# Graph network on one core: a fifth on-chip column, node numbers in group order, interleaved ranking and bf16 parts

**Profiler page.** One profiled execution on the slowest core, in us unless ns is written; L12 is line 12 of the kernel. 1 busy time (PEld: TensorE's weight loads), 2 busy tenths in 40 slices (PEclk: granted clock), 3 DMA queues, 4 the chain that ended last, 5 costly groups with the idle time before them and its releaser, 6 DMA issues.

```text
span 13977.8 us, 350673 instructions
## 1 busy us (share of the span) xinstructions
PE 9661.8 (69%) x80168; PEld 9189.3 (66%) x80169; DVE 9550.7 (68%) x37878; ACT 4247.1 (30%) x12450; POOL 10040.1 (72%) x10294
## 2 busy tenths in 40 slices
PE   0000002777757777678787799999677777899999
PEld 0000002777757777677777699999566665899999
DVE  7881003777768877777776566666888888666666
ACT  1000000000000000000000466666577775566665
POOL 3777775777767777677777677777477776777776
PEclk9995556888878888788888555555788887555555
DMA  0110112333322222111111111111111111111111
GB/s 24 26 26 25 26 26 43 46 47 46 46 38 42 42 42 43 34 30 26 26 27 27 26 27 27 27 27 27 22 30 30 30 30 26 30 27 26 27 27 27
DMA packets 973490, 436.40 MB, mean 31 GB/s; under 512 B 731615, under 2 KB 819807, under 8 KB 972418
## 3 DMA queue, kind: packets, MB, share of 16 engines
q0 software_dynamic: 329280, 316.62, 13.6%
q10 hardware_dynamic: 520512, 70.69, 3.0%
q1 hardware_dynamic: 123522, 47.30, 1.4%
HBM read 382.81 MB, written 44.50 MB: 31 GB/s over the span
## 4 chain that ended last, share of the span: by engine, by line
PE 40%; POOL 23%; issue 15%; DVE 9%; DVEq 5%; ACT 5%; DMA 2%; ACTq 1%; POOLq 0%; SPq 0%
POOL area L561 13%; PE bank L1868 12%; POOL packed L539 10%; PE bank L1944 8%; PE bank L1936 7%; PE bank L1846 5%; PE bank L1927 4%; DVEq L420 3%; DMA area<-table,idx 2%; PE bank L1918 2%; PE bank L2029 1%; ACT OHT L1624 1%; ACT ZR L1615 1%; DVE area L608 1%; ACT ZR L1618 1%
## 5 line engine op out<-in xcount | busy, mean ns | idle before, releaser
L561 POOL DMA_INDIRECT area<-table,idx x8722 | 8506.5, 975 | 3190.8 <-issue 2419.4
L1868 PE MATMUL bank<-area,OHT 128*128 128x192 bf16 x14700 | 1957.8, 260 | 800.8 <-DVE OHT L904 797.9
L539 POOL DMA_INDIRECT packed<-area,slab_pos x1568 | 1533.4, 978 | 682.9 <-issue 495.4
L1671 ACT ACTIVATE OHB<-bank,const 128x512 bf16<-128x512 f32 x150 | 103.0, 687 | 6152.0 <-PE bank L1856 4878.6
L1868 PEld LDWEIGHTS bank<-area,OHT 128*128 128x128 bf16 x14700 | 1412.6, 110 | 835.2 <-DVE OHT L904 807.4
L1846 PE MATMUL bank<-area,OH 128*128 x9984 | 1616.8, 292 | 433.5 <-DVE ACC L974 354.9
L1868 PE MATMUL bank<-area,V 128*128 128x192 bf16 x14112 | 1875.8, 259 | 0.0
L1846 PEld LDWEIGHTS bank<-area,OH 128*128 128x128 f32 x9984 | 1457.4, 212 | 492.2 <-issue 478.9
L874 DVE TENSOR_SCALAR OH<-const,DL,W 128x128 f32<-128x128 f32 x4992 | 1570.5, 364 | 307.8 <-SPq L510 232.9
L1944 PE MATMUL bank<-ZR,OH 128*128 128x65 f32 x7040 | 1690.8, 419 | 62.4 <-DVE ZR L1180 61.9
L1944 PEld LDWEIGHTS bank<-ZR,OH 128*128 128x128 f32 x7040 | 1604.5, 333 | 91.6 <-issue 67.0
(11 more groups left out here) (318 smaller groups left out, 16018.7 us busy)
## 6 DMA issues: line engine op xcount, KB each, us to landing
area<-table,idx POOLq DMA_INDIRECT x8722, 2.5
area<-packed ACTq DMA_DIRECT2D x440, 64.0 KB
area<-packed ACTq DMA_DIRECT2D x832, 32.0 KB
area<-in_payload SPq DMA_DIRECT2D x98, 256.0 KB
packed<-area,slab_pos POOLq DMA_INDIRECT x1568
SRC<-area ACTq DMA_DIRECT2D x800, 1.0 KB
table<-area SPq DMA_DIRECT2D x6, 1690.0 KB, 5.4
idx<-SRC SPq DMA_DIRECT2D x588, 8.0 KB
```

The source lines that it names most:

```text
L539: pool.indirect_dma_start(out=packed_rows, out_offset=bass.IndirectOffsetOnAxis(ap=slab_pos[:, h, c:c + 1], axis=0), in_=slab[:, h, c, :], ...
L561: pool.indirect_dma_start(out=(GA if kind == ATT else G)[:, slot * 2 * BODY + 2 * q + c, :], out_offset=None, in_=table, in_offset=bass.In ...
L1868: o = pe.matmul(ps_rows[c // 2][:, c % 2 * 3 * D:(c % 2 + 1) * 3 * D], tile_hot(tile)[:, c * P:(c + 1) * P], table_parts[:, tile, :, :].re ...
```

**Starting point.**

| | before |
|---|---|
| time, median of 3 | 13983.65 us |
| profiled execution, its own time | 13979.62 us |
| its span | 13977.8 us |
| busy: GpSimd, TensorE, VectorE, ScalarE | 10040.1, 9661.8, 9550.7, 4247.1 us |
| first scatter; last scatter; first gather | 169.17; 2215.87; 2300.64 us |
| gathers of the convolution passes | 2300.64 to 4063.58, 4129.12 to 5872.53, 5960.83 to 7720.67 us |
| gathers of attention, MLP, attention | 7794.84 to 9781.17, 9929.72 to 11827.54, 11904.65 to 13913.23 us |
| second convolution pass, 4400 to 5400 us: gathers; VectorE idle until TensorE's sums came | 790; 77.1 us |
| ranking of the first placement on VectorE | 72.80 to 164.34 us |
| granted TensorE clock, mean: convolution passes | 0.83 to 0.87 of full |
| the same: attention passes | 0.50 to 0.51 (1.2 GHz) |

**Task.**

```
h = relu(layernorm(x))
x = x + gcn(h)        # 3 hyperbolic layers, each: agg[dst] += edge_weight * table[src]
x = x + attention(h, edge_attr_16)   # softmax over the edges of a dst, slope 0.01
x = x + mlp(h, edge_attr_8)          # relu(W1 [x[src], x[dst], e]) W2, summed by dst
x = x + attention(h)                 # softmax over the edges of a dst, slope 0.2
```

**Modification.**

- Ranking takes the buckets in pairs, with two sets of PSUM buffers, and waits only for the instruction that it needs. The schedule tables are made after two placements rather than ahead of the first.
- A table of first item numbers (`FIRST_OF`) and `to_groups` are gone. ScalarE's queue loads 32 columns of `packed` an iteration with one DMA, and VectorE makes the source numbers from them in group order (`sources`). Unpacking runs 2 iterations ahead instead of 5. The first table goes to DRAM straight from `ACC`.
- Convolution passes make 5 of the 32 columns on chip instead of 4: one-hot matrices are 640 wide, 6 buffers instead of 8, five tiles an item instead of four (`TILES_C`); `take_rows` has a third, half-wide reduction and comes at item 11 instead of 13.
- VectorE loads its words once a convolution iteration; the row numbers to wait for are taken from the same words (`words_and_quads`) instead of a second load.
- In attention the node's score and shift go to the edges as three bf16 parts each: the transposed one-hot matrices are bf16, four matmuls have 6 bf16 columns instead of 2 f32 ones, VectorE splits the shift (two more instructions an item) and adds the parts (a reduction more).

```diff
-AHEAD = 5
-ON_CHIP = 4
+AHEAD = 2
+ON_CHIP = 5
-SLOTS = 8
+SLOTS = 6
+TILES_C = 5
...
+        def words_and_quads(eng, i):
+
+            first = LAG - 1
+            words = [None] * first + values(eng, sched[0:1, ds(i * BODY + first, BODY + 2)], BODY + 2, TOP)
+            return words, [words[LAG + 4 * k] for k in range(BODY // 4 + 1)]
...
-            if u % 4 == 2 or (u == 0 and isinstance(i, int)):
-                eng.wait_ge(rows_here, (quad[(u + 2) // 4 if u else 0] & 1023) + (ROWS_BEFORE[n] + 1))
+            if u % 4 == 1 or (u == 0 and isinstance(i, int)):
+                eng.wait_ge(rows_here, (quad[(u + 3) // 4] & 1023) + (ROWS_BEFORE[n] + 1))
...
-                            for c in range(2):
+                            for c in range(1 if kind == GCN and q == fetched(n) - 1 else 2):
...
+                def ranks_of(bins_at):
...
+                    for c in each:
+                        own.wait(back)
+                        own.count(v.tensor_scalar(ps_mask[c], bucket[:, here], one[c], None, ALU.is_equal))
+                    for c in each:
+                        own.wait(back)
+                        own.count(v.tensor_tensor_scan(ps_scan[c], ones[:, 0:1].to_broadcast(width), ps_mask[c],
+                                                       carry[c], ALU.mult, ALU.add))
...
+                with v.Fori(0, NB // 2) as b:
+                    own.n = b * 10 + at0
+                    ranks_of([b * 2, b * 2 + 1])
...
-                    for tile in range(u * TILES_A_STEP, min((u + 1) * TILES_A_STEP, T)):
+                    for tile in range(u * TILES_C, min((u + 1) * TILES_C, T)):
                         need(v, tile_used, j + max(tile - SLOTS + 1, 0))
                         v.tensor_scalar(tile_hot(tile), code, float(tile), None, ALU.is_equal).then_inc(tile_ready, 1)
...
-                    if on_chip and u == 13:
+                    if on_chip and u == 11:
                         take_rows(i)
...
-                            words = items_of(v, WORD_OF, i, LAG, TOP)
+                            if kind == GCN:
+                                words, body.quad = words_and_quads(v, i)
+                            else:
+                                words = items_of(v, i, LAG, TOP)
                             body.t, body.cols = Tiles(words, 10), Slots(words)
-                            if kind != MLP:
-                                body.quad = quads_of(v, i)
...
+            def sources(j):
+
+                v.wait_ge(group_in, j * 16 + 16)
+                need(v, src_made, j)
+                words = group_rows[:, :, SRC_AT].bitcast(I32)
+                own.count(v.tensor_scalar(itmp[:, 0, :], words, P - 1, None, ALU.bitwise_and))
+                own.count(v.tensor_scalar(itmp[:, 1, :], words, 7, None, ALU.logical_shift_right))
+                own.wait()
+                v.scalar_tensor_tensor(SRC[:, ds(j * (2 * BODY), 2 * BODY)], itmp[:, 0, :], float(TP), itmp[:, 1, :],
+                                       ALU.mult, ALU.add).then_inc(src_made, 1)
...
-                        o = pe.matmul(ps_e[r % 2][:, 2 * c:2 * c + 2], OHT_A[:, r % 2, c, :], pair[:, r, :], start=True, stop=True)
+                        o = pe.matmul(ps_e[r % 2][:, 6 * c:6 * c + 6], OHT_A[:, r % 4, c, :], upper6[:, r, 1:7, 1], start=True, stop=True)
```

More of the change, by code:

```diff
@@ L75 @@
 LN_EPS = 1e-5
-assert 7 * KC <= CA * NA + 2 * NG + BODY * 2 * D8 + COLS * ROW and RING_A * 2 * BODY * ROW <= COLS * ROW + 2 * TP * D + TP * ROW
+assert RING_A * 2 * BODY * ROW <= COLS * ROW + 2 * TP * D + TP * ROW
 assert STEPS_N % 2 == 1 and KC % (2 * BODY) == 0 and NCH % RING == 1
@@ L82 @@
 assert max(PLACED) * 2 * SLAB <= 512 and sum(PLACED) * 2 * SLAB == KC and KC % (2 * SLAB) == 0
-assert NS * P >= N_EDGES and P * SCHED >= NG + BODY and P * SCHED >= NGR + 2 * BODY
+assert NS * P >= N_EDGES and P * SCHED >= NG + BODY and NCH == ITER - 3
 C_ID, C_TRI, C_IOTA, C_ONE, C_BIN, C_GRP = 0, P, 2 * P, 3 * P, 4 * P, 4 * P + NB
@@ L109, in __init__, with wait @@
         self.eng, self.sem, self.n = eng, sem, 0
-    def wait(self):
-        need(self.eng, self.sem, self.n)
+    def wait(self, back=0):
+        need(self.eng, self.sem, self.n - back)
     def count(self, instruction):
@@ L228, in build @@
         EL = sb("EL", [P, 8, CA])
-        pair = sb("pair", [P, 8, 2])
+        words6 = sb("words6", [P, 8, 7])
+        upper6 = words6[:, :, :].rearrange("p r k -> p (r k)").bitcast(BF16).rearrange("p (r k h) -> p r k h", k=7, h=2)
+        both = sb("both", [P, 2, CA, 2])
+        er4 = sb("er4", [P, TP, 4])
+        er3 = sb("er3", [P, TP, 3], BF16)
         E8S = sb("E8S", [P, 8, P], BF16)
@@ L294, in build @@
         ps_ty = [bank[6], bank[1]]
-        ps_code = bank[4]
+        ps_code = [bank[4][:, c * P:(c + 1) * P] for c in range(4)] + [bank[1][:, 0:P]]
         ps_rows = [bank[2], bank[3], bank[7], bank[0]]
@@ L346, in build @@
         tile_ready, tile_used = sem("tile_ready"), sem("tile_used")
-        taken = [sem(f"taken{k}") for k in range(ON_CHIP // 2)]
+        taken = [sem(f"taken{k}") for k in range(3)]
         GCN, ATT, MLP = "gcn", "att", "mlp"
@@ L507, in rows_of @@
                         for q in range(BODY // 2 * h, end):
+                            if PLAN[n][0] == GCN and q == end - 1 and h == 1:
+                                sp.wait_ge(gathered[LANDS[n]][q], i * 16 + (landed(n) // 2 + 16))
+                                continue
                             sp.wait_ge(gathered[LANDS[n]][q], i * 32 + (landed(n) + 32))
@@ L512, in rows_of @@
                             indices(i + 1, h)
+                    if PLAN[n][0] == GCN:
+                        sp.wait_ge(taken[2], i + (n * NCH + 1))
+                        sp.sem_inc(rows_here, 1)
                     for q in range(fetched(n), BODY):
@@ L581, in _, with upper @@
             own = Own(v, dve_done)
+            def upper(word):
+                return word.bitcast(BF16)[:, 1:2]
             asked = [0]
@@ L710, in _ @@
[L710 to L715, removed]
-            c1 = 0
-            for units in PLACED:
+            c1 = 0
@@ new lines, in _ @@
+            for j, units in enumerate(PLACED):
+                if j == TABLES_AT:
+                    item_counts(9, cum_a)
+                    item_words(groups_a, cum_a, 9, NGA - 1, sched_ai[:, :])
+                    item_counts(8, cum)
+                    item_words(groups, cum, 10, NGR - 1, sched_i[:, :])
+                    own.wait()
+                    v.tensor_copy(grp[:, 0:1], floors[:, 0:1]).then_inc(sched_made, 1)
+                    v.memset(itmp[:, :, :], 0).then_inc(sched_made, 1)
@@ L720, in _ @@
                 c0, c1 = c1, c1 + units * 2 * SLAB
                 here = slice(c0, c1)
-                ps_mask, ps_scan = bank[3][:, 0:c1 - c0], bank[4][:, 0:c1 - c0]
-                at0 = own.n
[L724 to L734, removed]
@@ L735, in _ @@
-                own.n = at0 + 5 * NB
+                width = [P, c1 - c0]
+                ps_mask, ps_scan = [[bank[k + 2 * c][:, 0:c1 - c0] for c in range(2)] for k in (3, 4)]
+                def ranks_of(bins_at):
+                    one = [bins[:, bass.ds(b, 1)] for b in bins_at]
+                    carry = [base[:, bass.ds(b, 1)] for b in bins_at]
+                    each, back = range(len(bins_at)), len(bins_at) - 1
+                    for c in each:
[5 more added lines that the diff above has]
+                                                       carry[c], ALU.mult, ALU.add))
+                    for c in each:
+                        own.wait(back)
+                        own.count(v.scalar_tensor_tensor(ps_mask[c], bucket[:, here], one[c], ps_scan[c],
+                                                         ALU.is_equal, ALU.mult))
+                    for c in each:
+                        own.wait(1 if c else back)
+                        own.count(v.tensor_tensor(rank[:, here], rank[:, here], ps_mask[c], ALU.add))
+                        own.count(move(carry[c], ps_scan[c][:, c1 - c0 - 1:c1 - c0]))
@@ L736, in _ @@
+                own.wait()
+                at0 = own.n
+                with v.Fori(0, NB // 2) as b:
+                    own.n = b * 10 + at0
+                    ranks_of([b * 2, b * 2 + 1])
+                own.n = at0 + 10 * (NB // 2)
+                if NB % 2:
+                    ranks_of([NB - 1])
                 own.wait()
@@ L909, in take_rows @@
                     need(v, agg_ready, i * BODY + gb)
-                    for k in range(ON_CHIP // 2):
-                        q = BODY - ON_CHIP // 2 + k
+                    for k in range(2):
                         got = ps_rows[k][:, 0:6 * D].rearrange("p (s k c) -> p s c k", s=2, k=3)
-                        v.tensor_reduce(G[:, on_chip_col(i, q), 0:D], got, AX.X, ALU.add).then_inc(taken[k], 1)
+                        v.tensor_reduce(G[:, on_chip_col(i, BODY - 2 + k), 0:D], got, AX.X, ALU.add).then_inc(taken[k], 1)
```

(90 more changed lines are left out.)

148 lines of the change are left out of this document (78 added, 70 removed).

**After the run.** The edit cost 6.5% of the run time.

The changed kernel takes 14897.62 us (median of 8 runs, 14884.76 to 14908.31) against 13986.83 us before in the same comparison: 1.0651 times as long, 95% interval 1.0639 to 1.0662, so 911 us slower. The prediction of 14015 us, 31 us above the kernel before, had the direction and missed the time by 883 us.

A forecast was written before the change was run, and what follows sets the result against it. It took GpSimd's gathers to pace most of the kernel, with TensorE and VectorE together just as slow in the second convolution pass. Sum: 13984 + 205 + 50 - 55 - 68 - 40 - 60, about 14016 us; predicted 14015, range 13850 to 14160.

The forecast's parts named there:

- The direction: Whole kernel: slower 0.50, within 0.2% 0.18, faster by over 0.2% 0.32; forecast 14015 us.
- That TensorE and VectorE were already as slow as GpSimd: Second convolution pass: an even step of 34.12 us, with VectorE waiting for TensorE's sums, not for fetched rows.
- The table part of an iteration, estimated at 25.8 us: Convolution passes: the fifth column's 49 added matmuls make the part with table matmuls grow from 23 us to 25.8 us.
- Six items behind it at 6.1 us: Convolution iteration after the table part: six items at 0.75 us each on VectorE, 6.1 us with row reductions, against 3.5.
- The word load at 1.6 us: VectorE, each convolution iteration: loading words falls from 2.49 us to about 1.6 us.
- The first pass at 36.4 us a step (50 us more), the third at 33.6 (55 us less): Convolution passes: first steps by about 36.4 us, costing 50 us; third, without unpacking, by 33.6 us, gaining 55 us.
- 38.3 forecast: Second convolution pass: step of 38.3 us, 49 x 4.2 = 205 us more.
- The gains, estimated at 108 us ahead of the first items and 60 us in attention: Before the items: 68 us from the first scatter, 40 us from items starting earlier; attention with bf16: 30 us a pass.
- the first scatter: Start of the kernel, at 169 us: comes about 68 us earlier, as tables leave its path and ranking is interleaved.
- The gap of 83.82 us before the first gather: GpSimd ahead of the first gather: shrinks as numbers no longer wait for unpacking; items start some 40 us earlier.
- The rival, that the extra columns hide under VectorE's work (13630 us): Convolution passes follow GpSimd, 62 us less each, about 13630 us; no own chance, faster by over 0.2% got 0.32.

**Why the prediction was right in direction and wrong in size.**

**The main cause.** The fifth on-chip column, with the schedule of five tiles an item that came with it, turned the convolution passes from stages in which GpSimd's gathers followed each other without a break into stages in which GpSimd waits for TensorE, and TensorE and VectorE for each other. With the column and its schedule undone and all else kept, the kernel took 13954.5 us instead of 14897.6, 943 us less. The second cause is the single word load, which starts at word 16 i + 7: started at word 16 i, it alone took off 454 us (14443.4 us). With both undone the kernel took 13777.6 us, 205 us less than the kernel before on the same chip (13983.1 us). The two overlap: together they take off 1120 us, not 943 + 454. With the load put right the column and its schedule cost 666 us, and with the column and its schedule undone the load costs 177 us.

**The direction: right, partly by luck.** The sum came out 31 us above the kernel before, what was left of terms of 40 to 205 us with both signs, and slower was given 0.50. The two largest losses were not foreseen: that of the load not at all, that of the stretch behind the table part only in part.

**That TensorE and VectorE were already as slow as GpSimd: right for the second pass.** The prediction read this from an even step of 34.12 us and from VectorE waiting for sums. In the second pass GpSimd now waits 247.5 of 1000 us for TensorE to free the ring, where in a like window before no wait was longer than 0.3 us. In the third pass, where nothing is unpacked, there was room: with the load and the number of tiles put right, five columns step by 34.09 us there, and GpSimd again waits 0.3 us at most.

**The table part of an iteration, estimated at 25.8 us: right.** In the second pass its ten items take VectorE 24.7 us, with 25 matmuls and one item's sums every 2.48 us on TensorE. From the first table matmul to the last it is 25.9 us (median) in the second pass, 26.5 and 26.8 us in the first and third.

**Six items behind it at 6.1 us: the first step that failed.** These are the items of an iteration without table work, in which VectorE adds each item's sum from TensorE. Measured: 9.5 us in the second pass (10.2 us in the third, 7500.61 to 7510.81). The term took 0.75 us an item from a part in which TensorE kept up. In fact one of these adds waits 1.21 us for TensorE to finish the table part, and another waits 1.74 us (2.20 us in the third pass) because TensorE first spreads the five codes of the next iteration's on-chip columns. In this stretch TensorE has little to do (busy 6.97 of 13.10 us in the third pass), and its granted clock falls: 0.59 from 7502.5 to 7515.6 us, and 1.00 from 7523 us on in the table part after it. The ten spreading matmuls take 2.45 us there and 1.99 us in the second pass, where with four tiles an item they take 1.33 us at full clock. The Trainium skill, page "TensorE: Matmul & The Clock Gate", section "What's actually happening", says that the throttled clock is the default and that activity releases it; the trace agrees, with 0.160 us a table matmul behind the idle stretch and 0.082 us later. With four tiles an item instead of five, and the same work, the kernel took 14508.7 us: 389 us of the loss are this schedule (291 us with the load put right too). Most iterations of the first pass show the six items at full clock: 8.15 us (median), with the spreading in 1.33 us. So the waits alone make some 2 us of the excess over 6.1, and the fallen clock 1 to 2 us more in the other two passes (medians 9.36 and 10.20 us).

**The word load at 1.6 us: the second step that failed.** The prediction put a load of 18 words at 1.6 us, what one of 24 words takes, as if only their number counted. It took 4.05 us. Each of the 156 iterations paid it, against 1.60 + 0.59 us for the two loads that it replaced. A load of 24 words from the same start, tried with four columns, took 5.37 us. The Trainium skill, page "Runtime: NRT & Kernel Launch", section "Instruction fetch mechanics", puts a register load at about 200 ns a register even in bulk, speaking of loads from HBM. The slow loads here, from the core's own buffer, agree (4.05 / 18 = 0.225 us, 5.37 / 24 = 0.224 us), the others do not (1.60 / 24 = 0.067 us), and there the measurement decides. By the page's figure 18 words would be estimated at 3.6 us.

**The first pass at 36.4 us a step (50 us more), the third at 33.6 (55 us less): wrong, and the third step that failed.** They stepped by 40.86 and 40.96 us. Both hold the two terms above. With the load and the number of tiles put right the first pass came to 37.35 us, the second to 38.67 (38.3 forecast) and the third to 34.09, within 1 us of the forecast; so most of the missed step lies in these two terms. But the forecast's own steps do not give its sum. From the measured steps before (33.63 and 33.75 us) they make 49 x (36.4 - 33.63) = 136 us more in the first pass, and 49 x (33.75 - 33.6) = 7 us less in the third. The 50 and -55 us are near what the pace of the gathers gives (28 x 1.27 = 35.6 us an iteration), while the second pass was counted from its step of 34.12 us. In the run that came within 1 us of all three steps, the three passes took 364 us more than before, where the forecast gave them 200. In the changed kernel, first gather to first gather, they took 1109 us more.

**The gains, estimated at 108 us ahead of the first items and 60 us in attention: the sums near, the parts not.** The first tile instruction came 127 us earlier (2324.2 to 2197.1 us). Of that the first scatter gave 53 us, not 68 (169.2 to 116.6 us). The gap of 83.82 us before the first gather shrank to 7.95 us. The attention passes took 40 and 18 us less, not 30 each. TensorE fell from 988 to 758 busy us in 1000, but GpSimd's 1568 gathers took 1986 us before and 1988 us after: they already bounded these passes, and the gain lies behind the last gather.

**The rival, that the extra columns hide under VectorE's work (13630 us): refuted.** With the load and the tiles an item put right, five columns still took 14152.5 us against 13777.6 with four. Only in the third pass, without unpacking, did they hide, and gain 30 us. The range of 13850 to 14160 us was too narrow for a sum in which two terms had been carried over from stretches with another clock and another start of the load.

**What to carry to other kernels.**

Work moved off the engine that paces a stage pays only if the engines that take it have room in the same stretch of the iteration: here GpSimd gave up 1.27 us an iteration and TensorE took on 4.0 us, and where VectorE also unpacks, the two already stood at GpSimd's step. Bunching the added work (five tiles an item instead of four) is not neutral: the stretch behind it, in which TensorE idles and its clock falls, cost 389 us with the same instructions. When a load into registers is merged with another, look at where it starts, not only at how many words it brings. Count every pass of a forecast from one base: a step measured in the trace and a pace of gathers are not to be mixed in one sum.

**What the runs showed of the hardware that was not expected.**

A load into registers on VectorE's queue depends on its start. From word 16 i, 8 i or 4 i it took 0.59 us for 5 words, 1.10 for 16, 1.60 for 24 and 1.85 for 25, which fits 0.1 us and 0.25 us for every four words begun; from word 16 i + 7 it took 4.05 us for 18 words and 5.37 for 24, 0.22 us a word. No other start was tried on this queue, so what it is about word 16 i + 7 (an odd start, or one that is no multiple of four) stays open.

Time saved in an iteration is not always time gained. The second pass stepped by 34.13 us in the kernel before, with loads of 2.19 us, and in that with four columns and one load of 1.85 us; and by 37.54 and 37.55 us with loads of 4.05 and 5.37 us. In the last two the difference went into how long TensorE stayed at 1.2 GHz at the head of the iteration, 5.9 us with the shorter and 3.2 us with the longer load. Near 40.95 us a value recurs too, in kernels with unlike work: 40.93 us (five columns, load from word 16 i) and 40.97 us (four tiles an item, the slow load) in the second pass, 40.96 us (the changed kernel) in the third. No run shows why the step takes such values.
